# Other batches of rows fetched by SyncE and ScalarE in a graph kernel's gathers

### Which function is being tuned?

```python
def mean_agg(x):
    return segment_sum(x[src], dst, num_segments=N) * inv_deg
h = relu(layernorm(x))
neigh1 = mean_agg(h)                       # round 0, a sum
neigh2 = mean_agg(neigh1)                  # round 1, a sum
x = x + 0.5 * neigh1 + 0.5 * neigh2
h = relu(layernorm(x))

def conv(X, W_msg, W_edge, W_root, b):     # rounds 2 and 3, maxima
    msg = X[src] @ W_msg + edge_attr @ W_edge
    agg = segment_max(msg, dst, num_segments=N)     # 0 where a node has no edge
    return agg + X @ W_root + b
c1 = leaky_relu(conv(h, W1...))
c2 = leaky_relu(conv(c1, W2...))
out = x + c2
```

### Which lines change?

In the sums the two engines fetch one group in 72 each, no longer one in 64, so five batches in place of six; the maxima keep one in 72. The last whole column ends at edge 199,936, and 64 edges are left over. Their rows are fetched one by one by SyncE into a new buffer `tail` at the start of every round, before its groups aside, each with a register load of its own. GpSimd leaves out the last two columns; `tail` holds zeros for padding. The semaphores of the ring's slots now count on through all rounds. The diff, cut to its core:

```diff
-SPAN = {0: 8, 1: 8, 2: 9, 3: 9}
-SEATS = {0: (2, 3), 1: (2, 3), 2: (0,), 3: (0,)}
+PLAN = {r: {0: (9, 2), 1: (9, 3)} for r in (0, 1)} | {r: {0: (9, 0)} for r in (2, 3)}
 SWEEPS = -(-GROUPS // RING)
 LAST = GROUPS - (SWEEPS - 1) * RING
 W = GRP * P
-SIDES = {r: (SWEEPS - 1) // SPAN[r] for r in SPAN}
-ASIDE = {r: [(b + 1) * SPAN[r] * RING + seat for b in range(SIDES[r]) for seat in SEATS[r]] for r in SPAN}
+WHOLE = E // P
+REST = E - P * WHOLE
+SIDES = {r: {e: (SWEEPS - 1) // span for e, (span, _) in PLAN[r].items()} for r in PLAN}
+ASIDE = {r: {(b + 1) * PLAN[r][e][0] * RING + PLAN[r][e][1]: (e, b) for e in PLAN[r] for b in range(SIDES[r][e])} for r in PLAN}
...
+        tail = sb("tail", [P, COLS - WHOLE, X])
...
+        def came(r, slot):
+
+            return 16 * sum(min(WHOLE - g * GRP, GRP) for k in range(r) for g in range(slot, GROUPS, RING) if g not in ASIDE[k])
+
         def sweeps(engine, r, body):
 
-            body(0, RING, 0, False)
+            marked = sorted({g // RING for g in ASIDE[r]})
+
+            def passed(i):
+
+                return {seat: sum(g // RING < i and g % RING == seat for g in ASIDE[r]) for _, seat in PLAN[r].values()}
+
+            body(0, RING, passed(0), {})
             next_to = 1
-            for b in range(SIDES[r]):
-                at = (b + 1) * SPAN[r]
-                with engine.Fori(next_to, at) as i:
-                    body(i, RING, b, False)
-                body(at, RING if at < SWEEPS - 1 else LAST, b, True)
+            for at in marked + [SWEEPS - 1]:
+                if next_to < at:
+                    with engine.Fori(next_to, at) as i:
+                        body(i, RING, passed(at), {})
+                if at >= next_to:
+                    body(at, RING if at < SWEEPS - 1 else LAST, passed(at), {g % RING: ASIDE[r][g] for g in ASIDE[r] if g // RING == at})
                 next_to = at + 1
-            if next_to < SWEEPS:
-                with engine.Fori(next_to, SWEEPS - 1) as i:
-                    body(i, RING, SIDES[r], False)
-                body(SWEEPS - 1, LAST, SIDES[r], False)
 
         def side_rows(engine, r, e, b, p):
 
-            at = bass.ds(b * (SPAN[r] * RING * GRP) + (SPAN[r] * RING + SEATS[r][e]) * GRP, GRP)
+            span, seat = PLAN[r][e]
+            at = bass.ds(b * (span * RING * GRP) + (span * RING + seat) * GRP, GRP)
             for k, row in enumerate(numbers(engine.engine, src_sb[p:p + 1, at], N - 1)):
                 engine.dma_start(side[p:p + 1, e, k, 0:D], tables[r][bass.ds(row, 1), :]).then_inc(side_in[r, e][k % 2], 16)
 
+        def tail_rows(engine, r):
+
+            for p in range(REST):
+                row, = numbers(engine.engine, src_sb[p:p + 1, WHOLE:WHOLE + 1], N - 1)
+                engine.dma_start(tail[p:p + 1, 0, 0:D], tables[r][bass.ds(row, 1), :]).then_inc(tail_in, 16)
+
         def side_sums(engine, r, e):
 
             for s in range(2):
                 engine.wait_ge(tstored[r][s], 16 * (CHUNKS // 2))
-            with engine.Fori(0, SIDES[r]) as b:
-                engine.wait_ge(picked[r], b * (SPAN[r] * RING) + (SEATS[r][e] + 1))
+            if e == 0:
+                engine.wait_ge(prep, PREP_ALL)
+                tail_rows(engine, r)
+            span, seat = PLAN[r][e]
+            with engine.Fori(0, SIDES[r][e]) as b:
+                engine.wait_ge(picked[r], b * (span * RING) + (seat + 1))
                 for p in range(P):
                     side_rows(engine, r, e, b, p)
 
...
-                units = 2 * SPAN[r]
-                with sp.Fori(0, SIDES[r]) as b:
-                    sp.wait_ge(rows_ps[r], b * (SPAN[r] * RING) + (SEATS[r][0] + 1))
+                tail_rows(sp, r)
+                span, seat = PLAN[r][0]
+                units = 2 * span
+                with sp.Fori(0, SIDES[r][0]) as b:
+                    sp.wait_ge(rows_ps[r], b * (span * RING) + (seat + 1))
                     for t in range(units):
-                        unit(b * SPAN[r] + (1 + t // 2), t % 2, UNIT)
+                        unit(b * span + (1 + t // 2), t % 2, UNIT)
                         for p in range(t * P // units, (t + 1) * P // units):
                             side_rows(sp, r, 0, b, p)
-                with sp.Fori(SIDES[r] * SPAN[r] + 1, SWEEPS - 1) as i:
+                with sp.Fori(SIDES[r][0] * span + 1, SWEEPS - 1) as i:
...
                     for j in range(GRP):
                         c = g * GRP + j
+                        if c >= WHOLE:
+                            continue
                         pool.indirect_dma_start(rows[:, g % RING, j, 0:D], None, tables[r][:, :],
                                                 bass.IndirectOffsetOnAxis(src_sb[:, c:c + 1], 0)
-                                                ).then_inc(landed[r][g % RING], 16)
+                                                ).then_inc(landed[g % RING], 16)
 
...
-                def gathered(i, j, b, aside):
-
-                    if aside and j in SEATS[r]:
-                        e = SEATS[r].index(j)
+                def gathered(g, i, j, seen, here):
+
+                    if j in here:
+                        e, b = here[j]
                         for k in range(2):
                             pe.wait_ge(side_in[r, e][k], (b + 1) * (P * GRP * 8))
-                        return side[:, e]
-                    seen = i - b if j in SEATS[r] else i
-                    pe.wait_ge(landed[r][j], seen * (16 * GRP) + 16 * GRP)
-                    return rows[:, j]
-
-                def sum_windows(i, n, b, aside):
+                        return [side[:, e, k] for k in range(GRP)]
+                    got = [rows[:, j, k] for k in range(GRP)]
+                    held = GRP
+                    if known(g) and g == GROUPS - 1:
+                        pe.wait_ge(tail_in, (r + 1) * (16 * REST))
+                        held = WHOLE - g * GRP
+                        got[held:] = [tail[:, k] for k in range(GRP - held)]
+                    pe.wait_ge(landed[j], (i - seen.get(j, 0)) * (16 * GRP) + (16 * held + came(r, j)))
+                    return got
+
+                def sum_windows(i, n, seen, here):
 
...
+            step(dve.memset(tail[:], 0.0))
+            step(dve.memset(tail[:, :, D], 1.0))
+            step(dve.tensor_copy(tail[:, :, D + 1], node1[:, WHOLE:COLS]))
```

More of the change, by code:

```diff
@@ L67 @@
 PREP_START = 3
-PREP_ALL = 14
-PREP_MAX = 18
+PREP_ALL = 17
+PREP_MAX = 21
 assert CHUNK * CHUNKS == TILES and CHUNKS % 2 == 0 and RING == 2 * UNIT and UNIT < LAST < RING
-assert min(SEATS[0]) >= 2 and all(g < GROUPS for r in ASIDE for g in ASIDE[r])
+assert GRP * (GROUPS - 1) < WHOLE and REST > 0
+assert min(seat for _, seat in PLAN[0].values()) >= 2 and all(g < GROUPS - 1 for r in ASIDE for g in ASIDE[r])
 assert 6 * COLS <= TILES * D and N < NPAD
@@ L221, in gnn @@
         ranked = sem("ranks_in_psum")
-        side_in = {(r, e): [sem(f"side_rows_landed_{r}_{e}_half{k}") for k in range(2)] for r in rounds for e in range(len(SEATS[r]))}
-        landed = {r: [sem(f"rows_landed_{r}_slot{k}") for k in range(RING)] for r in rounds}
+        tail_in = sem("tail_rows_landed")
+        side_in = {(r, e): [sem(f"side_rows_landed_{r}_{e}_half{k}") for k in range(2)] for r in rounds for e in PLAN[r]}
+        landed = [sem(f"rows_landed_slot{k}") for k in range(RING)]
         fe_in = sems("flags_and_edge_features_in", maxima, 2)
@@ L488, in windows, with extract @@
                                  ).then_inc(folded[r], 1)
-                def extract(i, n, b, aside):
+                def extract(i, n, seen, here):
                     for j in range(n):
@@ L612, in sum_windows @@
                             pe.wait_ge(ids_ready, g + 1)
-                        got = gathered(i, j, b, aside)
+                        got = gathered(g, i, j, seen, here)
                         if after(g, 2):
@@ L617, in sum_windows @@
                         for k in range(GRP):
-                            m = pe.matmul(ps[0:w, at + k * P:at + (k + 1) * P], got[:, k, 0:w], hot[:, j % HOTS, k, :],
+                            m = pe.matmul(ps[0:w, at + k * P:at + (k + 1) * P], got[k][:, 0:w], hot[:, j % HOTS, k, :],
                                           start=True, stop=True)
@@ L626, in sum_windows, with rows_of @@
                                       start=(known(g) and g == 0), stop=last, skip_group_check=True).then_inc(counted, 1)
-                def rows_of(i, g, slot, b, aside):
+                def rows_of(i, g, slot, seen, here):
                     u, q = slot // UNIT, slot % UNIT
@@ L632, in rows_of @@
                         pe.wait_ge(fe_in[r][u], i * 32 + 32)
-                    got = gathered(i, slot, b, aside)
+                    got = gathered(g, i, slot, seen, here)
                     if after(g, 2):
@@ L638, in rows_of @@
                     for k in range(GRP):
-                        m = pe.matmul(ps[0:D, at + k * P:at + (k + 1) * P], got[:, k, 0:D], ident[:, :],
```

(17 more changed lines are left out.)

### What does the profiler show before the change?

How to read it: one execution, slowest core, us unless ns; L and a number is a source line. 1 busy time by engine, 2 the same in 40 slices (tenths; PEclk the granted TensorE clock), 3 DMA queues, 4 the chain that set the end, 5 groups by cost and what they waited for, 6 DMA issues and landing times.

```text
span 12954.8 us, 159623 instructions
## 1 busy us (share of the span) xinstructions
PE 5550.6 (43%) x25651; PEld 4050.8 (31%) x25651; DVE 3319.1 (26%) x7071; ACT 1412.0 (11%) x4686; POOL 5990.7 (46%) x6403
## 2 busy tenths in 40 slices
PE   2131322313231221313125666666667666656666
PEld 2121211212121211212114444444445444444444
DVE  4231322314231211212123222222223222222223
ACT  1000000000000000000003212112223212212122
POOL 5352533525262533526234545445454545545454
PEclk6555555555555555555556766666667666767677
DMA  2010101101110110101011222222222222222222
GB/s 68 19 31 16 32 19 22 29 16 31 33 34 15 27 21 19 31 15 34 16 22 42 63 62 63 58 62 63 62 63 61 62 62 63 59 64 63 60 64 66
DMA packets 340727, 554.04 MB, mean 43 GB/s; under 512 B 216104, under 2 KB 216104, under 8 KB 315176
## 3 DMA queue, kind: packets, MB, share of 16 engines
q0 software_dynamic: 195840, 301.20, 11.3%
q1 hardware_dynamic: 131332, 243.87, 7.5%
q10 hardware_dynamic: 12836, 2.56, 0.1%
HBM read 522.27 MB, written 24.87 MB: 42 GB/s over the span
## 4 chain that ended last, share of the span: by engine, by line
SPq 54%; issue 38%; PE 3%; another core or an unknown queue 2%; DVE 1%; DMA 1%; ACT 1%; POOL 0%; ACTq 0%; DVEq 0%; POOLq 0%
SPq L276 41%; SPq L289 12%; SPq L339 1%; SPq L341 1%; PE ps L639 1%; PE ps L637 1%; PE ps L723 0%; DVE arena L860 0%; PE ps L736 0%; PE ps L661 0%; ACT arena L462 0%; PE ps L618 0%; DMA side<-table 0%; DMA table<-arena 0%
## 5 line engine op out<-in xcount | busy, mean ns | idle before, releaser
L417 POOL DMA_INDIRECT rows<-table,src_sb x6120 | 5795.5, 947 | 6377.6 <-PE ps L618 2076.0
L618 PE MATMUL ps<-arena,rows 128*98 128x128 f32 (+1 forms) x6064 | 1430.1, 412 | 2634.2 <-DVE comp L845 2204.0
L845 DVE TENSOR_TENSOR comp<-comp,ps 98x128 f32 (+1 forms) x3128 | 893.6, 286 | 4895.8 <-PE ps L618 2528.0
L860 DVE TENSOR_TENSOR_SCAN arena<-arena,ps 96x512 f32<-96x512 f32 x782 | 997.3, 1275 | 4347.7 <-PE ps L639 2451.3
L618 PEld LDWEIGHTS ps<-arena,rows 128*98 128x98 f32 (+1 forms) x6064 | 1191.0, 264 | 2892.6 <-DVE comp L845 2159.8
L637 PE MATMUL ps<-arena,we 32*96 32x512 f32 x1564 | 1142.6, 818 | 1635.2 <-DMA arena<-in_eat 1123.1
L661 PE MATMUL ps<-arena 128*96 128x128 f32 x6256 | 1128.5, 340 | 236.3 <-issue 197.2
L639 PEld LDWEIGHTS ps<-ident,rows 128*96 128x96 f32 x6176 | 940.8, 209 | 916.2 <-issue 915.9
L639 PE MATMUL ps<-ident,rows 128*96 128x128 f32 x6176 | 1169.0, 345 | 64.9 <-issue 64.3
L618 PE MATMUL ps<-arena,side 128*98 128x128 f32 (+1 forms) x192 | 45.3, 422 | 2512.9 <-DMA side<-table 2512.9
L828 DVE TENSOR_TENSOR arena<-ps,meta 128x512 f32<-128x512 f32 x1564 | 1052.4, 673 | 160.7 <-issue 151.3
(11 more groups left out here) (91 smaller groups left out, 1294.0 us busy)
## 6 DMA issues: line engine op xcount, KB each, us to landing
side<-table SPq DMA_DIRECT2D x11264, 0.4 KB
arena<-flags SPq DMA_DIRECT2D x194, 768.0 KB
side<-table ACTq DMA_DIRECT2D x6144, 0.4 KB
rows<-table,src_sb POOLq DMA_INDIRECT x6120
arena<-in_eat SPq DMA_DIRECT2D x194, 256.0 KB
table<-arena SPq DMA_DIRECT2D x56, 336.0 KB, 2.7
out<-xs SPq DMA_DIRECT2D x13, 336.0 KB
xs<-in_x SPq DMA_DIRECT2D x6, 672.0 KB, 5.4
```

Source lines behind the costliest of these rows:

```text
L417: pool.indirect_dma_start(rows[:, g % RING, j, 0:D], None, tables[r][:, :], bass.IndirectOffsetOnAxis(src_sb[:, c:c + 1], 0)).then_inc(lan ...
L618: m = pe.matmul(ps[0:w, at + k * P:at + (k + 1) * P], got[:, k, 0:w], hot[:, j % HOTS, k, :], start=True, stop=True)
L845: dve.tensor_tensor(win, win, ps[0:w, of:of + P], ALU.add).then_inc(folded[r], 1)
L860: dve.tensor_tensor_scan(run[:, slot % SCANS], fe[0:D, slot // UNIT, q * W:(q + 1) * W], ps[0:D, ROWS + slot % 2 * BANK:ROWS + slot % 2 * ...
```

### How fast was the old version?

| | before |
|---|---|
| time, median of three | 12924.75 us |
| profiled execution: its time / its span | 12956.59 us / 12954.8 us |
| busy PE / PEld / DVE / ACT / POOL | 43% / 31% / 26% / 11% / 46% |
| round 0 (sum), first group to last window | about 84 to 3415 us |
| round 1 (sum) | about 3540 to 6890 us |
| round 2 (maximum) | about 7013 to 9870 us |
| round 3 (maximum) | about 10017 to 12870 us |
| indirect gathers of GpSimd | 6120 |
| rows fetched one by one by SyncE / ScalarE | 11264 / 6144 |

### What happened to the run time?

Change in run time: -2.9%.

The changed kernel takes 12553.49 us (median of nine runs, 12481.34 to 12591.92) where the kernel before took 12924.88 us: a ratio of 0.9709, 95% interval 0.9688 to 0.973. The profiled execution has a span of 12545.5 us, before 12954.8 us: 409 us less.

What follows compares the result with a forecast made beforehand. TensorE's waits for groups fetched aside were taken to bound the sums, SyncE's rows the maxima; 12924.75 - 480 (sums) + 120 (maxima) - 6 (fewer gathers at each end) = about 12560 us, range 12430 to 12720.

Steps and rivals of the forecast that it cites:

- the longer batch: In the sums: nine sweeps make a batch of 280 gathers last 578 us, not 548, with five batches a sum, not six.
- The main cause: In the sums: TensorE waits for the groups fetched aside, 12 pairs costing 2512.9 us, about 209 us each.
- Two prices of a row: SyncE in the sums: 53 rows per 100 us while GpSimd gathers, 173 once it stands still, 0.58 us a row.
- The end of a sum: After a sum's last batch: 28 groups left, eight already fetched, 78 gathers, about 113 us against some 15 us before.
- The tail in the sums: SyncE in each sum: 64 tail rows with own register loads, about 0.93 us each, 60 us in all.
- What each sum saves: Each of the two sums: about 240 us saved, both 480 us.
- The tail in the maxima: SyncE sets the maxima's pace at 96 rows per 100 us; tail rows charged 60 us each maximum, 120 us together.
- The way to a slower kernel: All rounds: tail rows at 3 us, 190 us a round, none coming back, 13080 us; chance of slower 0.04.

### Why was the prediction right, and where its steps missed?

The forecast was 12560 us and a range of 12430 to 12720 us; 12553.49 us were measured. The direction, the time and the mechanism held; four terms of the sum were mis-sized, the longer batch and the end of a sum too cheap, the tail rows too dear in the sums and above all in the maxima, and these misses offset each other in part.

**The main cause.** In the sums TensorE waits for the groups fetched aside, row by row, by SyncE and ScalarE, and GpSimd stands behind it with a full ring (its eight slots for gathered groups), so a sum is about as long as its batches together (a batch is the stretch from one pair of such groups to the next). With nine sweeps (of eight groups each) to a batch a sum has five pairs, no longer six. In round 0 they come in four steps of 584 us where there were five of 545 us, and in round 1 in four of 592 us where there were five of 555 us. Three runs show that this is the cause. The longer batch alone, without the tail (the 64 rows that SyncE fetches one by one at the start of each round), gave a ratio of 0.9614, and the tail alone 1.0075, so the gain comes from the batches. With no group aside in the sums at all the ratio was 0.827, and a sum took 2260 us, at GpSimd's own pace of 68 gathers in 100 us; the groups aside make up nearly all the time above that.

**Two prices of a row: held, but the longer batch was under-sized.** The prediction said that SyncE gets 53 rows out in 100 us while GpSimd gathers and 173 once it stands still, so that a longer batch costs only some of the gathers' time more. After the change it was 56 and 175 rows. A fixed price of 1.07 us a row (548 us by 512 rows) would have left the batch at 548 us and the longer batch alone at a ratio of 0.933. With half of GpSimd's gathers left out, the same 512 rows took 392 us, which no fixed price allows. But the batch was to grow by 30 us, from 548 to 578 us, and it grew by 39 and 37 us, to 584 and 592 us. In round 0 the time in which GpSimd gathers grew to 406 us, as forecast, but SyncE got out only some 19 rows more in it, 220 in place of 201 (means of four batches and of three), where the forecast had 24 more.

**The end of a sum: near, by a miscount.** 113 us were forecast for the groups after the last batch; it was 126 us in round 0 and 122 us in round 1. The forecast counted 28 groups and 78 gathers at 69 in 100 us. There are 27 groups left, which makes 74 gathers, and GpSimd made them in 103 us, 72 in 100 us:

```profile
L443 POOL DMA_INDIRECT rows<-table,src_sb x74: 938/944/953, 3082.1 to 3184.6; - x74
```

The forecast left out 6.5 us before the first of these gathers and 16 us from the start of the last to TensorE's last matmul; the four gathers too many covered a part of that by luck.

**The tail in the sums: over-sized.** 60 us a sum were forecast, a register load and other work of 0.93 us for each row. The 64 rows took SyncE 153 us in round 0, 2.4 us each, but the first pair of groups aside came only 63 us later, of which 39 us are the longer batch: 24 us net, and 34 us in round 1 by the same sum. The run with the tail alone beside the run with the longer batch alone, both on one chip, gives 36 and 38 us. While SyncE fetches the tail GpSimd gathers on, and SyncE makes up for the lost rows at the cheap price when GpSimd stands still: 64 rows at 0.58 us would be 37 us, an estimate.

**What each sum saves: 240 us forecast, 208 and 226 us measured.** Fewer and longer batches saved 348 and 372 us where 398 were forecast. The end took 116 and 112 us more than before, where 98 were forecast, and the tail 24 and 34 us, where 60 were forecast. The largest miss is the growth of the batch.

**The tail in the maxima: the step that failed in size.** 60 us each were charged, as if SyncE had no time to spare there; the maxima grew by 10 and 14 us. With the tail alone they were 29 and 4 us longer than with the longer batch alone, on one chip. The trace of the kernel before shows why. These are SyncE's waits in the first 70 us of round 2 (line, releaser: us in total, times, longest), before the change, and then its timeline in the same place after it (start, duration, what):

```profile
SPq L339 <- DVE arena L860: 47.5, 1, 47.5
SPq L337 <- PE ps L639: 14.2, 1, 14.2
SPq L344 <- DMA table<-arena: 2.2, 1, 2.2
```

```profile
6570.94 0.43 SPq L363 DMA_DIRECT2D arena<-in_eat  x1
6572.08 105.17 SPq L294 DMA_DIRECT2D tail<-table  x64
6678.03 0.32 SPq L361 DMA_DIRECT2D arena<-flags  x1
6678.45 0.37 SPq L363 DMA_DIRECT2D arena<-in_eat  x1
6679.62 10.23 SPq L288 DMA_DIRECT2D side<-table  x19
```

Before the change SyncE stood idle for 62 us there, for TensorE's first group and VectorE's first scan, before it could begin with its rows. The tail of 105 us fills that hole. SyncE's first row aside comes 109 us after GpSimd's first gather where it came 65 us after it, and the first group aside is used 22 us later than before (27 us in round 3). The four batches that follow were 14 and 7 us shorter together. Why half of the 44 us came back before the first group aside, and more after it, is not shown.

**The sum.** Forecast: -480 us in the sums, +114 us in the maxima (120 less 6), -366 us. Measured in the traces: -434 us and +25 us, -409 us; in the timed medians -371 us. That the total came so near is in part luck: a saving of 46 us too much in the sums stood against a charge of 89 us too much in the maxima, and the traced difference is itself 38 us larger than that of the medians.

**The way to a slower kernel** that the prediction named, tail rows at their full price with nothing given back, would have cost 190 us a round. The tail rows alone cost 0.75% (0.54 to 0.97%), 97 us over all four rounds.

### What carries over to other kernels?

Where work is handed to a second engine, read the pace of that engine apart for the time in which the first one works and the time in which it stands still: the mean of a batch (1.07 us a row) described neither of the two (1.87 and 0.58 us), and a change moves time between them. When the first engine stands still for a third of each batch because of the help it gets, take the help away once and measure: here the kernel without any group aside in the sums took 0.827 of its time, while the longer batch alone took 0.9614. And before a new piece of work is charged to an engine in full, look for a wait at the place where it is put; 62 us of it were free here.

### What did the runs show of the hardware that was not expected?

GpSimd's gathers slow the rows of SyncE and ScalarE, but those rows hardly slow the gathers: GpSimd made 69 gathers in 100 us beside 53 rows of SyncE and 68 of ScalarE, 68 in the run with no rows of theirs at all, and 72 at the end of a sum, when no rows were left. While it gathers, a row of SyncE takes 1.87 us, without it 0.58 us. The DMA engines aren't full then; their busy share is 0.16 to 0.17. The Trainium skill ("DMA: Bandwidth & Descriptors", section "Issuing engines are not separate DMA queues") says that DMAs started by the scalar, sync and gpsimd engines run on the same 16 DMA engines and interleave, and that issuing from several engines saves only the time it takes to start them. No run here tests that by itself. With GpSimd alone as issuer the sums took 2260 and 2253 us where they took 3336 and 3404 us, but there four indirect gathers stood in for the 512 single-row DMAs of a group, so the kind of DMA changed with the engine that starts it. The Trainium skill ("Perfetto Trace Analysis", section "DMA Optimizations") also says that balancing DMAs over the engines that can issue them may help where descriptor generation is the limit. In these sums it didn't, though each gather handed over became 128 single-row DMAs there: the 12 pairs of groups handed over cost TensorE 2512.9 us of waiting, and without them the kernel took 0.827 of its time.

With half of the gathers left out, SyncE's rows came at 87 in 100 us though GpSimd still made 65 gathers in that time. At most eight gathers under way at once changed nothing (49 rows, ratio 0.9993), and busier TensorE and VectorE didn't slow the rows. What sets the price of a row beside the gathers is open.
